# Attention and experts on one core: side work placed in other batches, four token-row buffers

**Profile.** One profiled execution on the slowest core, in us unless ns is written; L12 is line 12 of the kernel. 1 busy time (PEld: TensorE's weight loads), 2 busy tenths in 40 slices (PEclk: granted clock), 3 DMA queues, 4 the chain that ended last, 5 costly groups with the idle time before them and its releaser, 6 DMA issues.

```text
span 2063.5 us, 71635 instructions
## 1 busy us (share of the span) xinstructions
PE 1789.7 (87%) x25216; PEld 1542.5 (75%) x25217; DVE 1100.1 (53%) x4030; ACT 924.4 (45%) x3389; POOL 1126.7 (55%) x1166
## 2 busy tenths in 40 slices
PE   2678888989889888888888797299999999999996
PEld 2467777767777677677677676289999999999996
DVE  3245665657666556555555554544454444544443
ACT  1334444545454445444444444244444444444443
POOL 0344666656666566655565565544555555555554
PEclk8677999999999999988988897599999999999998
DMA  2686776777676667776676765567777777777774
GB/s 86 111 126 130 134 142 133 151 131 147 134 145 136 127 137 141 138 124 119 130 129 124 135 123 108 157 154 155 159 163 162 158 159 161 164 161 157 159 164 80
DMA packets 248061, 286.59 MB, mean 139 GB/s; under 512 B 23961, under 2 KB 212697, under 8 KB 247536
## 3 DMA queue, kind: packets, MB, share of 16 engines
q1 hardware_dynamic: 206528, 228.02, 51.8%
q0 software_dynamic: 41280, 55.11, 17.7%
HBM read 200.36 MB, written 85.19 MB: 138 GB/s over the span
## 4 chain that ended last, share of the span: by engine, by line
DMA 35%; PE 23%; issue 19%; POOL 8%; DVE 7%; SPq 6%; ACT 1%; POOLq 1%; DVEq 0%; ACTq 0%
DMA out<-f_y,f_id 20%; DMA v_win<-v_pad 8%; DMA slots<-xn,pos 5%; PE ps_s L603 4%; PE ps_o L629 3%; PE ps_vy L703 3%; PE ps_qk L564 3%; PE ps_vy L663 3%; POOL out L1280 2%; DMA v_pad<-v_sb 2%; PE ps_t L613 2%; PE ps_vy L687 2%; SPq L497 2%; PE ps_qk L571 2%; POOL slots L1247 2%
## 5 line engine op out<-in xcount | busy, mean ns | idle before, releaser
L1280 POOL DMA_INDIRECT out<-f_y,f_id x212 | 344.7, 1626 | 351.1 <-DMA out<-f_y,f_id 283.4
L1208 POOL TENSOR_TENSOR s_sb<-s_sb,rs 128x300 f32<-128x300 f32 x336 | 194.9, 580 | 454.4 <-DVE rs L969 450.2
L1083 ACT ACTIVATE s_sb<-ps_s,mx 128x100 f32<-128x100 f32 x784 | 264.3, 347 | 328.6 <-DVE mx L957 323.7
L730 PE MATMUL pf_h<-f_xT,f_w 128*128 128x256 f32 x1696 | 384.9, 380 | 3.9 <-DMA f_w<-in_W 2.5
L730 PEld LDWEIGHTS pf_h<-f_xT,f_w 128*128 128x128 f32 x1696 | 314.7, 190 | 43.6 <-DMA f_w<-in_W 2.9
L629 PEld LDWEIGHTS ps_o<-pT,v_win 100*32 100x32 f32 x12544 | 151.1, 118 | 209.6 <-issue 133.9
L629 PE MATMUL ps_o<-pT,v_win 100*32 100x16 f32 x12544 | 184.5, 190 | 134.2 <-issue 42.3
L1041 DVE CAST f_hh<-f_h 128x512 fp32r<-128x512 f32 x212 | 106.3, 501 | 314.0 <-ACT f_h L1170 312.0
L1170 ACT ACTIVATE f_h<-pf_h,b_sb 128x256 f32<-128x256 f32 x424 | 178.0, 471 | 183.7 <-PE pf_h L730 102.4
L1247 POOL DMA_INDIRECT slots<-xn,pos x224 | 221.0, 987 | 58.1 <-issue 52.9
L757 PE MATMUL pf_y<-w_hi,f_hh 128*128 x848 | 244.1, 288 | 0.2 <-DVE f_t L1059 0.2
(11 more groups left out here) (134 smaller groups left out, 3734.9 us busy)
## 6 DMA issues: line engine op xcount, KB each, us to landing
v_win<-v_pad SPq DMA_DIRECT2D x560, 140.0 KB
f_w<-in_W SPq DMA_DIRECT2D x106, 512.0 KB, 4.1
f_x<-slots SPq DMA_DIRECT2D x106, 272.0 KB, 3.0
x_in<-in_x SPq DMA_DIRECT2D x56, 224.0 KB
v_pad<-v_sb SPq DMA_DIRECT2D x224, 56.0 KB
x_res<-in_x SPq DMA_DIRECT2D x56, 224.0 KB
out<-x_sb SPq DMA_DIRECT2D x56, 224.0 KB
slots<-xn,pos POOLq DMA_INDIRECT x224
```

The source lines that it names most:

```text
L730: mm = pe.matmul(pf_h[2 * n.parity + half][:, k, :], f_w1[:, n.slot(4), c, P * hc:P * hc + P], f_xT[:, n.parity, c, :], start=(c == 0), st ...
L1083: mm = act.activation(s_sb[:, kb, t, :], ps_s[kb % 2][:, t], ACT.Exp, bias=mx[:, kb, t:t + 1], accum_out=sm[:, kb, t:t + 1])
L1208: pool.tensor_tensor(s_sb[:, kb, 0:n, :], s_sb[:, kb, 0:n, :], rs[:, kb, 0:n].unsqueeze(2).broadcast_to([P, n, KK]), ALU.mult).then_inc(pr ...
L1280: pool.indirect_dma_start(out, bass.IndirectOffsetOnAxis(ap=f_id[:, i.slot(4), h, :], axis=0), f_y[:, i.parity, h, :], None, compute_op=AL ...
```

**Starting point.**

- time, median of 3: 2047.64 us
- the profiled execution, its own time: 2065.29 us
- span in its profile: 2063.5 us
- mean granted TensorE clock: 0.915
- busy: TensorE / VectorE / ScalarE / GpSimd: 87% / 53% / 45% / 55%

**Computes.**

```python
# x: (4, 56, 56, 256) float32, 12544 tokens; 8 heads of 32; window 7x7; 8 experts, hidden 512
q, k, v = (_ln_c(x) @ w.T + b for each of wq, wk, wv)        # layer norm, eps 1e-6
logits = einsum('ndhw,ndkhw->nkhw', q, unfold_7x7(k)) * 32 ** -0.5
out = einsum('nkhw,ndkhw->ndhw', softmax(logits, axis=1), unfold_7x7(v))
x = x + out @ wo.T + bo
t = _ln_t(x)                                                 # layer norm, eps 1e-5
probs = softmax(t @ gate_w + gate_b)
top2_vals, top2_idx = top_k(probs, 2)                        # cw: the two values, else 0
x = x + sum over e of cw[:, e] * (gelu(t @ W1[e] + b1[e]) @ W2[e] + b2[e])
```

**Patch.**

`xn2`, `pos` and the semaphore `tokens_dispatched` go from two to four buffers. On VectorE the residual addition goes from place 1 to 3 and its statistics, moments and variance two places later each, the value addition from 11 to 13, the input statistics, moments and variance from 13, 14, 15 to 8, 11, 12, and the input normalisation from 21, 22 to 17, 18. On GpSimd q is spread in batches 0 and 2 (before 1 and 2), the input's scale is made in batch 3 (before 4), and the four scatters go one each to batches 3, 4, 5 and 1 of the next band (before two each in 3 and 4). TensorE turns the normalised input in batch 5, for band j+3, where it did so in batch 0, for band j+2.

```diff
@@ -141,8 +141,8 @@
         b1_sb = sb("b1_sb", [P, E, HC])
         b2_sb = sb("b2_sb", [P, E, C])
         w2_first = sb("w2_first", [P, 4, W2E])
-        xn2 = sb("xn2", [P, 2, 2, ROW])
-        pos = sb("pos", [P, 2, 4], mybir.dt.int32)
+        xn2 = sb("xn2", [P, 4, 2, ROW])
+        pos = sb("pos", [P, 4, 4], mybir.dt.int32)
         early = ExitStack()
         keep_sb = sb
 
@@ -276,7 +276,7 @@
         v_stored = [sem(f"v_stored{p}", 64 * NBANDS // 2) for p in range(2)]
         v_window_loaded = [sem(f"v_window_loaded{p}", 16 * KS * NBANDS // 2) for p in range(2)]
         x1_stored = [sem(f"x1_stored{p}", 16 * NBANDS // 2) for p in range(2)]
-        tokens_dispatched = [sem(f"tokens_dispatched{p}", 64 * NBANDS // 2) for p in range(2)]
+        tokens_dispatched = [sem(f"tokens_dispatched{p}", 64 * NBANDS // 4) for p in range(4)]
         scores_made = sem("scores_made", NBAT)
         maxima_made = sem("maxima_made", NBAT)
         exponentials_made = sem("exponentials_made", NBAT)
@@ -509,7 +509,7 @@
                 load_second(e, late_weights_loaded)
 
             sp.wait_ge(table_steps, 1)
-            for p in range(2):
+            for p in range(4):
                 sp.wait_ge(tokens_dispatched[p], totals[id(tokens_dispatched[p])])
             for e in range(E):
                 end = nc.values_load(t_ci[0:1, e:e + 1], engines=[mybir.EngineType.SP], min_val=0, max_val=(E - 1) * NS + NTOK,
@@ -574,15 +574,6 @@
             def body(j):
                 for k in range(BATS):
                     n, o, g3 = j.at(2), j.at(-2), j.at(-3)
-                    if k == 0 and n.inside:
-                        for count in due(ln1_done, n.lin(2, 2)):
-                            pe.wait_ge(ln1_done, count)
-                        for count in due(ln2_turned_kept, j.lin(1, -2)):
-                            pe.wait_ge(ln2_turned_kept, count)
-                        for count in due(k_kept, n.lin(1)):
-                            pe.wait_ge(k_kept, count)
-                        turn(xn, ps_tr).then_inc(ln1_turned, 1)
-
                     if j.inside:
                         if k == 0:
                             for count in due(q_spread, j.lin(G, G)):
@@ -670,7 +661,7 @@
                             pe.wait_ge(ln2_done, count)
                         for count in due(ln1_turned_high, j.lin(1, 3)):
                             pe.wait_ge(ln1_turned_high, count)
-                        turn(xn2[:, o.parity], ps_tr).then_inc(ln2_turned, 1)
+                        turn(xn2[:, o.slot(4)], ps_tr).then_inc(ln2_turned, 1)
                     if k == 2 and n.inside:
                         for count in due(q_kept, n.lin(1, 1)):
                             pe.wait_ge(q_kept, count)
@@ -703,6 +694,15 @@
                                 mm = pe.matmul(ps_vy[0:HT, h, :], heads, wo[w][:, g, :],
                                                start=(at == 0), stop=(at == len(parts) - 1))
                         mm.then_inc(attention_projected, 1)
+                    n3 = j.at(3)
+                    if k == 5 and n3.inside:
+                        for count in due(ln1_done, n3.lin(2, 2)):
+                            pe.wait_ge(ln1_done, count)
+                        for count in due(ln2_turned_kept, j.lin(1, -1)):
+                            pe.wait_ge(ln2_turned_kept, count)
+                        for count in due(k_kept, n3.lin(1)):
+                            pe.wait_ge(k_kept, count)
+                        turn(xn, ps_tr).then_inc(ln1_turned, 1)
 
             run(pe, body)
             pe.wait_ge(table_steps, TAB_STEPS)
@@ -796,7 +796,7 @@
                 dve.tensor_tensor(w[1][:], w_raw[:, at], w[0][:].bitcast(F32), ALU.subtract).then_inc(projection_weights_low, 1)
 
 
-            dve.tensor_copy(xn2[0:HT, 1, :, C + E], num_sb[0:HT, :]).then_inc(first_numbers_set, 1)
+            dve.tensor_copy(xn2[0:HT, 3, :, C + E], num_sb[0:HT, :]).then_inc(first_numbers_set, 1)
             dve.wait_ge(first_numbers_set, 1)
 
             def stats(src, st, done):
@@ -829,7 +829,7 @@
                     for count in due(v_made, n2.lin(1)):
                         dve.wait_ge(v_made, count)
                     dve.tensor_tensor(x_hl[1][:], ps_qk[:], x_hl[0][:].bitcast(F32), ALU.subtract).then_inc(ln1_turned_low, 1)
-                if at == 1 and o.inside:
+                if at == 3 and o.inside:
                     for count in due(attention_projected, o.lin(1, 1)):
                         dve.wait_ge(attention_projected, count)
                     for count in due(residual_biased, o.lin(1, 1)):
@@ -838,15 +838,15 @@
                         dve.wait_ge(x1_stored[o.parity], count)
                     dve.tensor_tensor(x1_sb[0:HT, o.parity], ps_vy[0:HT], x_res[0:HT, o.parity],
                                       ALU.add).then_inc(x1_made, 1)
-                if at == 3 and o.inside:
+                if at == 5 and o.inside:
                     for count in due(x1_made, o.lin(1, 1)):
                         dve.wait_ge(x1_made, count)
                     stats(x1_sb[:, o.parity], st2, ln2_stats)
-                if at == 4 and o.inside:
+                if at == 6 and o.inside:
                     aggregate(st2, ln2_stats, mv2, ln2_moments, o)
-                if at == 5 and o.inside:
+                if at == 7 and o.inside:
                     variance(mv2, ln2_moments, ve2, 1e-5, ln2_variance, o)
-                if at == 11 and n2.inside:
+                if at == 13 and n2.inside:
                     for count in due(v_made, n2.lin(1, 1)):
                         dve.wait_ge(v_made, count)
                     for count in due(v_stored[n2.parity], n2.turn(64)):
@@ -857,24 +857,24 @@
                     h = at - 9
                     for count in due(ln2_scale, o.lin(1, 1)):
                         dve.wait_ge(ln2_scale, count)
-                    for count in due(tokens_dispatched[o.parity], o.turn(64)):
-                        dve.wait_ge(tokens_dispatched[o.parity], count)
-                    normalise(xn2[0:HT, o.parity, h, 0:C], x1_sb[0:HT, o.parity, h, :], mv2, rs2, h, ln2_done)
-                if at == 13 and n3.inside:
+                    for count in due(tokens_dispatched[o.slot(4)], o.turn(64, ring=4)):
+                        dve.wait_ge(tokens_dispatched[o.slot(4)], count)
+                    normalise(xn2[0:HT, o.slot(4), h, 0:C], x1_sb[0:HT, o.parity, h, :], mv2, rs2, h, ln2_done)
+                if at == 8 and n3.inside:
                     for count in due(x_loaded[n3.parity], n3.turn(16, 16)):
                         dve.wait_ge(x_loaded[n3.parity], count)
                     stats(x_in[:, n3.parity], st1, ln1_stats)
-                if at == 14 and n3.inside:
+                if at == 11 and n3.inside:
                     aggregate(st1, ln1_stats, mv1, ln1_moments, n3)
-                if at == 15 and n3.inside:
+                if at == 12 and n3.inside:
                     variance(mv1, ln1_moments, ve1, 1e-6, ln1_variance, n3)
                 if at == 19 and o.inside:
                     for count in due(logits_made, o.lin(1, 1)):
                         dve.wait_ge(logits_made, count)
                     dve.tensor_tensor(lg_sb[0:HT, o.parity], ps_vy[0:HT, :, 0:E], gb_sb[0:HT].broadcast_to([HT, 2, E]),
                                       ALU.add).then_inc(logits_kept, 1)
-                if at in (21, 22) and n3.inside:
-                    h = at - 21
+                if at in (17, 18) and n3.inside:
+                    h = at - 17
                     for count in due(ln1_scale, n3.lin(1, 1)):
                         dve.wait_ge(ln1_scale, count)
                     for count in due(ln1_turned, n3.lin(1)):
@@ -930,8 +930,8 @@
                                            w2[w].rearrange("p h k -> p (h k)").unsqueeze(2).broadcast_to([HT, 4, E]),
                                            ALU.mult))
                 if at == 29:
-                    step(dve.tensor_tensor(xn2[w, p, :, C:C + E], wk[w, :, 0, :], wk[w, :, 1, :], ALU.add))
-                    step(dve.tensor_scalar(xn2[w, p, :, C + E], xn2[w, 1 - p, :, C + E], float(BT), None, ALU.add))
+                    step(dve.tensor_tensor(xn2[w, o.slot(4), :, C:C + E], wk[w, :, 0, :], wk[w, :, 1, :], ALU.add))
+                    step(dve.tensor_scalar(xn2[w, o.slot(4), :, C + E], xn2[w, o.at(-1).slot(4), :, C + E], float(BT), None, ALU.add))
                 if at == 30:
                     for count in due(ranks_made, o.lin(1, 1)):
                         dve.wait_ge(ranks_made, count)
@@ -944,7 +944,7 @@
                 if at == 32:
                     step(dve.tensor_reduce(posf[w], pk8[w].rearrange("p h k e -> p (h k) e"), AX.X, ALU.add))
                 if at == 33:
-                    step(dve.tensor_copy(pos[w, p], posf[w]))
+                    step(dve.tensor_copy(pos[w, o.slot(4)], posf[w]))
 
             def body(j):
                 for k in range(BATS):
```

(21 more changed lines are left out.)

**Effect.** The edit cost 3.8% of the run time.

The kernel after takes 2132.05 us (median of four runs, 2108.49 to 2143.14) against 2044.11 us before: ratio 1.0385, 95% interval 1.0258 to 1.0513. The ratio compares fast executions alone, so it is not the quotient of the two medians. The forecast was 2004 us, a faster kernel; it is slower by 88 us.

What follows compares the result with a forecast made beforehand. TensorE was taken to set the attention stage's pace, with idle time. About half of 1.93 us, less a share of the value addition's delay, plus two small gains, made 0.8 us per band, 45 us in all: 2004 us, range 1950 to 2050.

Steps and rivals of the forecast that it cites:

- TensorE sets the pace and is idle 2.9 us per band: Attention stage: TensorE sets the pace but is not full, idle 108 of 800 us, 2.9 us per band.
- The four buffers give back half of VectorE's 1.93 us wait per band for the scatters, about 54 us: VectorE's second normalisation (L818) waits 1.93 us per band for scatters, up to 108 us over 56 bands; about half returns.
- The value addition half a batch later costs a share of 1.8 us per band: Attention stage: the value addition moves half a batch later, about 1.8 us, which offsets part of the gain.
- the way to the other side: Window load really binds, starting half a batch later: 0.5 us per band lost, about 2075 us; slower by over 1% 0.11.
- Moving work on GpSimd and turning the input earlier each give a few tenths of a us per band: Spread scatter issues clear GpSimd for probabilities; earlier input turn frees the first batch: each a few tenths us per band.
- The expert stage keeps its time: Expert stage: the change acts in the attention stage only, so the experts' time stays unchanged.

**Why the prediction was wrong.**

The main cause of the 3.9% is that the value addition was moved half a batch later, on a path that had no room for it: the value rows are stored to DRAM and loaded back as windows, a way nearly as long as a band, and with the addition 2.5 us later the window loads came to bind. With that move alone undone, the ratio to the time of before falls from 1.0385 to 1.0183, about 41 us, TensorE's wait for windows from 22.4 to 7.6 us per 800, and the share of the window loads in the chain of waits of that stretch (400 to 1200 us) from 22.0% to 10.0%. The other 1.8% is what the four buffers cost by themselves, with no order of work changed (1.0184). They make two tensors wider and so shift nearly all others in SBUF; with an unused tensor of 224 bytes, which puts the others back where they were modulo 512 bytes, the same four buffers gain 1.1%. All the other moves together come to nothing that the runs can see.

Placement has a further effect, which is a remedy and no measure of what the shift cost. An unused tensor of 32 bytes in the kernel after moves the window buffer from 480 modulo 512 to 0, where it had not been before the change either. It brings the ratio from 1.0385 to 1.0045, about 70 us, with the time per packet of the hardware queue down from 93.0 to 80.2 ns and TensorE's wait for windows from 22.4 to 1.8 us per 800. Putting all back to the old remainder, 192, leaves 1.0274. The gains of this gap and of the value addition take away the same wait and must not be added.

Step by step:

- **TensorE sets the pace and is idle 2.9 us per band.** Right, but idle time is not the whole of what is lost. In 800 us of the attention stage the kernel after has 15 us more of it, and also a lower mean clock, 0.88 against 0.91; together 717 fewer matmuls. One stop with what followed it: TensorE stood still for 4.4 us up to 619 us, and the next 9 us ran at half clock:

```profile
615.00:618.00 3.00, 0.00 (x0) 0.00 (x0) 0.00 (x0) 0.00 (x0) 1.71 (x3) 1.00 0.80 194
618.00:619.00 1.00, 0.00 (x0) 0.00 (x0) 0.00 (x0) 0.00 (x0) 0.00 (x0) 0.79 0.65 228
619.00:628.00 9.00, 8.98 (x138) 7.21 (x138) 3.21 (x19) 3.04 (x13) 2.98 (x4) 0.50 0.60 87
...
629.00:634.00 5.00, 5.00 (x113) 3.94 (x111) 3.83 (x8) 2.24 (x11) 2.43 (x3) 1.00 0.76 96
```

  (The third number from the end is the granted clock: 0.50 is the level of 1.2 GHz, 1.00 that of 2.4.) The Trainium skill, "TensorE: Matmul & The Clock Gate", section "What's actually happening", has the same two levels, set by how busy the array has been; the trace agrees, with 0.50 behind this stop and 1.00 again from 629 us. Long stops do not explain the lower mean clock by themselves: of 3 us or more there are ten in those 800 us of the kernel before and four in the kernel after. What lowered the mean is open.

- **The four buffers give back half of VectorE's 1.93 us wait per band for the scatters, about 54 us.** This is the largest step that failed. The wait went, 71.5 us to 0, but with the buffers alone, and the other tensors where they had been modulo 512 bytes, the gain is 1.1%, some 22 us. Of the 71.5 us, 34 came back in the normalisation itself: it now started beside GpSimd's q spread and took 1088 ns in place of 655. More went into waits for TensorE's scores (111 us to 127) and value matmuls (16 to 26). And the prediction put at nothing, without a reason, that wider buffers move every tensor behind them: as the change has them, with that shift, the four buffers alone lost 1.8%, some 38 us.

- **The value addition half a batch later costs a share of 1.8 us per band.** The right mechanism. The prediction gave the share no number; by its sum (half of 1.93, plus two terms of a few tenths, less the share, makes 0.8), with 0.2 to 0.4 us for each few tenths, it comes to 0.6 to 1.0 us per band, an estimate of 32 to 54 us over 56 bands. Measured: the addition came 2.5 us later, and that cost about 41 us. The share was about right, then, and the error lay in the gains set against it. The prediction did name this path as the way to the other side, with 2075 us and a chance of 0.11 for a slower kernel, which was too little: the store took 3 us, the ten window transfers were issued over 4 us, the load took 16 us, and nothing in the change shortened any of them.

- **Moving work on GpSimd and turning the input earlier each give a few tenths of a us per band.** Failed: with the value addition put back and all these moves kept, the kernel took 1.0183 of the time of before, no less than with the four buffers alone (1.0184). No run has the scatters or the turn alone. What the prediction left out is the q spread, which moved to stand right behind the residual bias and beside VectorE's product of two small SBUF tensors. That product's 1135 ns for four columns in the trace of the kernel before was a sign: it already waited out the bias of 1.28 us. In the kernel before, the q spread moved alone costs 1.3%. In the kernel after, that product grew by about 1.7 us per band, and the two normalisations shrank by 0.25 us each, because the q spread no longer ran beside them. Moving the q spread back there (ratio 1.0537) shows nothing of what the stall costs, as it then fell on two instructions ahead of the value addition and made it later still, 6.3 us behind the start of the value matmuls in place of 5.4. With the window loads eased by the 32-byte gap the product is the largest entry of the chain of waits, 11.7%; what it is worth there no run shows.

- **The expert stage keeps its time.** Right: 727 us in both.

What stays open is how placement acts. The time per packet is not set by it alone: with the window buffer at 192 modulo 512 a packet took 80.1 ns with the four buffers alone and 89.0 in the kernel after; at 480 it took 86.9 with the buffers alone, 86.7 in the kernel after with the value addition put back, and 93.0 in the kernel after. So the order of the work changes it as well, and it is in part a result of what else is under way. In the kernel before, a step from 192 to 224 cost 1.2%, with 83.2 ns for 81.6. No run held the window buffer on the 512-byte boundary in the kernel before, so it is not known whether that kernel would gain by it too, and none moved it without the tensors around it; that it is the window buffer, by far the largest of the traffic, is argued and not shown.

**What to carry to other kernels.**

A buffer made larger moves every tensor behind it. Before a change is judged, give the kernel the old placement by an unused tensor, and look at the time per packet of the queue (share x engines x time over packets); try a round boundary too, but then in the kernel before as well. Where a chain of store and reload is nearly as long as the period of the loop, be slow to move an instruction ahead of it later for the sake of even spacing. A tiny VectorE instruction with a mean near that of a GpSimd one may be waiting for it: look what runs beside it. And when such a stall is taken from one instruction, look for it in the next ones before calling it gone: here it stood in the second normalisation, in the product, or in the variance, as the GpSimd work was placed.

**What the runs showed of the hardware.**

- 32 bytes of placement were worth 70 us (ratio 1.0385 to 1.0045) with unchanged instructions, 93.0 against 80.2 ns per packet; the pieces of the windows are 1 KB each. The Trainium skill, "DMA: Bandwidth & Descriptors", section "How a descriptor splits into AXI transactions", says that a transaction must start on a 256-byte boundary, so that the first one of a piece that does not start there fetches bytes that are not used. That fits the kernel after with the window buffer at 0 modulo 512 (80.2 ns, against 89.0 at 192), and not the four buffers alone in the kernel before, which at 192 took 80.1 ns. By that rule a piece at 224 modulo 256 takes 32 bytes more than one at 192, of some 1248, an estimate of 2 to 3%; measured were 80.1 and 86.9 ns with the four buffers alone, which is more.
- A VectorE product of two SBUF tensors whose shortest call took 152 ns stood still through two GpSimd instructions in a row, 2.84 us, and not just through the one that ran when it started. Rewritten as four products of one column with one tensor input it took 0.57 us for the four, and the next product of two tensors stood still in its place.
- One tensor input did not always avoid it. In the kernel after with the q spread back in batches 1 and 2, a variance of 112 x 2 numbers, with one tensor as its input, took up to 2.66 us (its median is 0.16), and the one at 825.99 us ended with the q spread beside it (828.64 and 828.61 us); the normalisation of 112 x 256 took up to 1.52 us there, at its shortest 0.40.
